# One ring of eight PSUM banks in the FFN, absolute values on ScalarE, and an alternating order of the down-weight groups

**Profiler page.** The page is one execution under the profiler, slowest core; times in us unless marked ns, Lnnn a source line. Parts: engine busy times, 40 slices in busy tenths (PEclk is TensorE's granted clock), DMA queues, the critical chain, the costliest instruction groups (busy, mean ns, idle before and its releaser), DMA issues.

```text
span 2310.8 us, 31538 instructions; the slowest of 8 cores (2294.6 to 2310.8 us)
## 1 busy us (share of the span) xinstructions
PE 1804.0 (78%) x10416; PEld 626.1 (27%) x10416; DVE 1603.1 (69%) x1745; ACT 1380.3 (60%) x1472; POOL 57.7 (2%) x79
## 2 busy tenths in 40 slices
PE   1578878888888888888888885786687677777777
PEld 0233322222222222222222221232232233332333
DVE  3566557677666676666767667748588888888793
ACT  4444478888989998989898897865422111111200
POOL 0000010000000000000000010000000000000000
PEclk9799989999999999999999998999799998998989
DMA  9633254221311322222212145010232242333224
GB/s 273 140 107 78 51 174 156 70 83 61 92 55 54 82 60 74 79 65 61 65 61 83 61 107 173 29 42 22 70 108 93 91 139 99 110 127 109 91 91 137
DMA packets 124267, 215.10 MB, mean 93 GB/s; under 512 B 68304, under 2 KB 68432, under 8 KB 120528
## 3 DMA queue, kind: packets, MB, share of 16 engines
q1 hardware_dynamic: 93696, 149.12, 20.4%
q0 software_dynamic: 30128, 59.77, 9.6%
q10 hardware_dynamic: 288, 4.19, 0.6%
HBM read 186.98 MB, written 34.47 MB: 96 GB/s over the span
## 4 chain that ended last, share of the span: by engine, by line
PE 29%; DVE 19%; ACT 18%; DVEq 15%; issue 11%; DMA 6%; SPq 1%; ACTq 1%; POOL 0%; POOLq 0%
ACT pb L572 16%; PE s_ps L1138 6%; PE pv_ps L1156 5%; PE aux L1086 4%; PE sm_ps L1164 3%; PE gu_ps L1254 3%; DVEq L995 3%; DVE qt L997 2%; DVEq L959 2%; DVE hq L1013 2%; DMA xs<-x 2%; DVEq L711 2%; DMA wv<-wqkv 1%; PE pj_ps L1216 1%; PE pj_ps L1254 1%
## 5 line engine op out<-in xcount | busy, mean ns | idle before, releaser
L572 ACT ACTIVATE pb<-s_ps,negc 128x1024 bf16<-128x1024 f32 x1024 | 1064.3, 1113 | 152.8 <-PE s_ps L1140 145.6
L1138 PE MATMUL s_ps<-qb,kb 64*128 64x512 bf16 x1024 | 380.7, 386 | 142.0 <-ACT pb L572 130.6
L1140 PE MATMUL s_ps<-qb,kb 64*128 64x512 bf16 x1024 | 387.6, 393 | 0.0
L1156 PE MATMUL pv_ps<-pb,vb 128*64 128x512 bf16 x2048 | 326.4, 399 | 17.1 <-DVE so L837 16.4
L1086 PE MATMUL aux<-h,wqk 128*128 128x512 bf16 x768 | 233.2, 394 | 42.6 <-DVE nall L736 42.6
L611 ACT ACTIVATE qa<-qt 128x2048 bf16<-128x2048 f32 (+1 forms) x32 | 57.7, 1803 | 303.6 <-DVE qt L982 303.6
L1254 PE MATMUL pj_ps<-h2q,wgu 128*128 128x512 bf16 x704 | 180.4, 415 | 70.1 <-DVE hq L1013 69.8
L1254 PE MATMUL gu_ps<-h2q,wgu 128*128 128x512 bf16 x704 | 179.0, 413 | 49.4 <-DVE hq L1013 49.2
L1164 PE MATMUL sm_ps<-pb,ones 128*32 128x512 bf16 x2048 | 207.8, 396 | 0.0
L1276 PE MATMUL dn_ps<-hq,wd 128*128 128x512 bf16 x704 | 167.2, 398 | 42.1 <-DMA wd<-wq_dr 40.0
L1138 PEld LDWEIGHTS s_ps<-qb,kb 64*128 64x128 bf16 x1024 | 90.7, 93 | 397.9 <-issue 395.1
(11 more groups left out here) (131 smaller groups left out, 2099.0 us busy)
## 6 DMA issues: line engine op xcount, KB each, us to landing
wgu<-wq_dr SPq DMA_DIRECT2D x44, 1024.0 KB, 4.9
wd<-wq_dr SPq DMA_DIRECT2D x41, 512.0 KB, 4.5
xs<-x SPq DMA_DIRECT2D x8, 2048.0 KB, 11.4
wtile<-wmod POOLq DMA_DIRECT2D x16, 1024.0 KB, 5.5
wq_dr<-wout SPq DMA_DIRECT2D x32, 512.0 KB, 3.5
wtile<-wgate POOLq DMA_DIRECT2D x11, 1024.0 KB, 8.3
wtile<-wup POOLq DMA_DIRECT2D x11, 1024.0 KB, 6.5
wtile<-wdown POOLq DMA_DIRECT2D x10, 1024.0 KB, 7.1
```

Of the source, the lines that this page charges most:

```text
L572: e.activation(pbuf[G % NPB][:], s_ps[G % 2][:], AF.Exp, bias=negc[pp % 2][:], scale=0.125).then_inc(s_E, 1)
L1138: e.matmul(s_ps[G % 2][:, 0:512], kb[u][0:64, P * kt:P * (kt + 1)], qb[u][0:64, QS * qs:QS * (qs + 1)], start=True, stop=True, tile_positi ...
L1140: e.matmul(s_ps[G % 2][:, 512:1024], kb[u][64:128, P * kt:P * (kt + 1)], qb[u][64:128, QS * qs:QS * (qs + 1)], start=True, stop=True, tile ...
L1156: e.matmul(pv_ps[64 * hi:64 * hi + 64, :], vb[pp % 2][:, kt + u, 64 * hi:64 * hi + 64], pbuf[(G + u) % NPB][:, QS * hi:QS * (hi + 1)], sta ...
```

**Starting point.**

| | before |
|---|---|
| time, median of 3 runs | 2313.37 us (2310.91 to 2314.17) |
| the profiled execution: its time | 2312.31 us |
| its span in the profile (slowest core) | 2310.8 us |
| TensorE matmul busy | 1804.0 us (78%) |
| VectorE busy | 1603.1 us (69%) |
| ScalarE busy | 1380.3 us (60%) |
| DMA moved | 215.10 MB, 93 GB/s mean |

**Reference program.**

```
mod = silu(c) @ wmod            -> sa, ca, ga, sb, cb, gb   (ga, gb clamped away from 0)
h = layernorm(x) * (1 + ca) + sa
x = x + ga * attention(h)                       # qkv, softmax, projection + bias
h = layernorm(x) * (1 + cb) + sb
x = x + gb * ffn(h)

ffn(h): hq = fp4(h); t = silu(hq @ fp4(w_gate).T) * (hq @ fp4(w_up).T)
        return fp4(t) @ fp4(w_down).T
fp4(v): per block of 16: s = max(max|v| / 6, 1e-12)
        nearest of {0, .5, 1, 1.5, 2, 3, 4, 6} to |v| / s, times sign(v) * s
```

**Patch.**

- PSUM: gate, up and down tiles take banks in the order of use from one ring of eight; each product waits for the last reader of the bank that it is about to write.
- `absolute`: ScalarE writes |v| of a piece into `qa`; before, VectorE did that as the first of five steps of `scales` (a bitwise AND). `scales` now has four steps. `qa` has three buffers, and the absolute values of piece i are made once piece i-3 has been rounded.
- Down weights: the order in which the four groups are multiplied is (3,0,1,2), (0,1,2,3), (2,3,0,1), (2,0,1,3) for outputs m % 4 = 0, 1, 2, 3; before, it was always (0,1,2,3). The reloads follow that order, on one semaphore for each group.
- Room: `xsq` shares the buffers of `sq`, the reciprocals go into the free `qa`, and two constants live only in the early phases.

```diff
-        size = {"n": 2, "f": 5, "b": 3}
+        size = {"n": 2, "f": 4, "b": 3}
...
+        def begin(slot):
+            while ready and (ready[0] < 3 or ("b", ready[0] - 3) in ends):
+                i = ready[0]
+                if pieces[i][0] == "x" and not all(("n", k) in ends for k in ((pieces[i][1],) if pieces[i][1] < 2 else range(4, 8))):
+                    break
+                beside.setdefault(slot, []).append(("abs", ready.pop(0)))
...
             if not run:
                 ends[item] = slot
+                if item[0] != "b":
+                    beside.setdefault(slot, []).append(({"n": "mod", "f": "mag"}[item[0]], item[1]))
+                begin(slot)
...
+    ring = gu_x + pj_ps + dn_ps
+    DN_ORDER = ((3, 0, 1, 2), (0, 1, 2, 3), (2, 3, 0, 1), (2, 0, 1, 3))
...
+    def banks():
+        at, tenant, gu, dn = 0, [None] * 8, [], []
+        for kind, q in STAGES:
+            for i in range((FIC if kind == "up" else KC) * q, (FIC if kind == "up" else KC) * (q + 1)):
+                width = 2 if kind == "up" else 1
+                old = [tenant[(at + k) % 8] for k in range(width)]
+                (gu if kind == "up" else dn).append(
+                    (at % 8, max([n + 1 for k, n in filter(None, old) if k == "up"], default=0),
+                     max([n + 1 for k, n in filter(None, old) if k == "down"], default=0)))
+                for k in range(width):
+                    tenant[(at + k) % 8] = (kind, i)
+                at += width
+        return gu, dn
...
 # ScalarE
+        def absolute(i):
+            kind, k, n, w, c0, m = PIECES[i]
+            if kind == "x":
+                e.wait_ge(s_h2, k + 1)
+            else:
+                e.wait_ge(s_mu, FIC * k + c0 + n)
+            if i >= 3:
+                e.wait_ge(s_h2q if PIECES[i - 3][0] == "x" else s_hq, NTH[i - 3] + 1)
+            e.activation(qa[i % 3][:, 0:n * w].rearrange("p (c n) -> p c n", c=n), place(i), AF.Abs).then_inc(s_ab, 1)
...
         def after(slot):
-            for k in MOD_AT.get(slot, ()):
-                modulate(k)
-            for i in MAG_AT.get(slot, ()):
-                magnitude(i)
+            for kind, i in BESIDE.get(slot, ()):
+                {"mod": modulate, "mag": magnitude, "abs": absolute}[kind](i)
...
 # VectorE, scales(i)
-            e.tensor_scalar(qa_i[b][:, 0:n * w // 2].rearrange("p (c n) -> p c n", c=n), src_i,
-                            0x7fff7fff, None, ALU.bitwise_and)
-            e.drain()
-            yield
+            e.wait_ge(s_ab, i + 1)
+            if n == 2:
+                e.drain()
...
 # TensorE, up
-                    if n >= 2:
-                        e.wait_ge(s_mu, n - 1)
+                    if mu:
+                        e.wait_ge(s_mu, mu)
+                    if res:
+                        e.wait_ge(s_res, res)
...
 # TensorE, down
-                    if m >= 4:
-                        e.wait_ge(s_res, m - 3)
-                    for g, (c0, n) in enumerate(HG):
+                    order = DN_ORDER[m % 4]
+                    for g in order:
+                        c0, n = HG[g]
...
                         if oc == 0:
                             e.wait_ge(s_hq, 6 * q + HP0[g + 1])
```

More of the change, by code:

```diff
@@ L75, in sems @@
         return [sem(f"{name}{i}") for i in range(n)]
-    ones1x = sb("ones1x", [1, P], F32)
-    ident = sb("ident_sb", [P, P], F32)
     mean128 = sb("mean128", [P, P], BF16)
@@ L121, in build @@
     with contextlib.ExitStack() as m1:
+        ones1x = sb("ones1x", [1, P], F32, m1)
+        ident = sb("ident_sb", [P, P], F32, m1)
         wv_sb = sb("wv", [P, KC, D], BF16, m1)
@@ L137, in build @@
     with contextlib.ExitStack() as m3:
+        sb("ones1x_again", [1, P], F32, m3)
+        sb("ident_again", [P, P], F32, m3)
         O = sb("O", [P, KC, T], BF16, m3)
@@ L152, in build @@
         with contextlib.ExitStack() as m6a:
+            sb("consts_again", [P, 2 * P], F32, m6a)
             sb("O_again", [P, KC, T], BF16, m6a)
             xb = [sb(f"xb{i}", [P, QS], BF16, m6a) for i in range(2)]
-            xsq = [sb(f"xsq{i}", [P, QS], BF16, m6a) for i in range(2)]
             rstd = [sb(f"rstd{i}", [P, QS], F32, m6a) for i in range(2)]
@@ L160, in build @@
         qt = [sb(f"qt{i}", [P, QN], F32, m6) for i in range(2)]
-        qa = [sb(f"qa{i}", [P, QN], BF16, m6) for i in range(2)]
+        qa = [sb(f"qa{i}", [P, QN], BF16, m6) for i in range(3)]
         qs_ = [sb(f"qs{i}", [P, 512], F32, m6) for i in range(2)]
-        rc = sb("rc", [P, 512], F32, m6)
-        silu_sb = sq
+        xsq = silu_sb = sq
         with contextlib.ExitStack() as m6s:
@@ L170, in build @@
         gu_x = [psum(f"gu_ps{i}", P, QS, m6) for i in range(2)]
-    h2q_i, hq_i, qa_i = h2q[:].bitcast(I32), [v[:].bitcast(I32) for v in hq], [v[:].bitcast(I32) for v in qa]
-    g_ps, u_ps = [gu_x[0], pj_ps[0]], [gu_x[1], pj_ps[1]]
+    ring = gu_x + pj_ps + dn_ps
     WP = ([(src[:, :, 256 * j:256 * (j + 1)], 8, 256, wq_dr[2 * j + u])
@@ L214, in build @@
     d_wg, d_wd = sems("d_wg", 2), sems("d_wd", 4)
-    s_qt, s_qa = sem("s_qt"), sem("s_qa")
+    s_qt, s_qa, s_ab, s_spr = sem("s_qt"), sem("s_qa"), sem("s_ab"), sem("s_spr")
     s_gu, s_si, s_mu, s_hq = (sem(n) for n in ("s_gu", "s_si", "s_mu", "s_hq"))
-    s_dc, s_dn, s_res, d_out = (sem(n) for n in ("s_dc", "s_dn", "s_res", "d_out"))
+    s_dc = sems("s_dc", 4)
+    s_dn, s_res, d_out = (sem(n) for n in ("s_dn", "s_res", "d_out"))
     def barrier(e, k):
@@ L239, in plan @@
     def plan():
-        pieces, order, count, ends = [], [], {}, {}
+        pieces, order, count, ends, beside, ready = [], [], {}, {}, {}, []
         queue, run, pending = [], [], []
-        size = {"n": 2, "f": 5, "b": 3}
+        size = {"n": 2, "f": 4, "b": 3}
         def push_x(k):
@@ L249, in push_x @@
             queue.append(("f", len(pieces) - 1))
+            ready.append(len(pieces) - 1)
         def push_h(q, g):
@@ L322, in plan, with place @@
                                      or (nk == "down" and pc[0] == "h" and pc[1] == nq)])
[L323 to L332, removed]
+        assert not queue and not pending and not run and not ready
+        return pieces, order, count, beside
+    PIECES, ORDER, COUNT, BESIDE = plan()
+    NTH = [sum(p[0] == PIECES[i][0] for p in PIECES[:i]) for i in range(len(PIECES))]
+    def place(i):
+        kind, k, n, w, c0, m = PIECES[i]
+        return h2q[:, :, w * k:w * (k + 1)] if kind == "x" else hq[k % 2][:, c0:c0 + n, w * m:w * (m + 1)]
+    def banks():
[11 more added lines that the diff above has]
+        return gu, dn
+    GU_AT, DN_AT = banks()
     def prog_sync(e):
@@ L428, in prog_sync @@
                     nxt = m + 1
[L430 to L433, removed]
+                    for g in DN_ORDER[m % 4]:
+                        per = HG[g][1] // 2
+                        if g < 3 and nxt < 4 * KC and nxt % (KC // per) == 0:
+                            if g == DN_ORDER[m % 4][-1]:
+                                e.wait_ge(s_dn, m + 1)
+                            else:
+                                e.wait_ge(s_dc[g], sum(DN_ORDER[i % 4][-1] != g for i in range(m + 1)))
                             e.dma_start(wd[g][:], wq_dr[WD0[g] + (nxt // (KC // per)) % per]).then_inc(d_wd[g], 16)
@@ L610, in magnitude @@
             e.wait_ge(s_qt, i + 1)
-            e.activation(qa[i % 2][:, 0:size], qt[i % 2][:, 0:size], AF.Abs, scale=4194304.0).then_inc(s_qa, 1)
+            e.activation(qa[i % 3][:, 0:size], qt[i % 2][:, 0:size], AF.Abs, scale=4194304.0).then_inc(s_qa, 1)
+        def absolute(i):
+            kind, k, n, w, c0, m = PIECES[i]
+            if kind == "x":
+                e.wait_ge(s_h2, k + 1)
+            else:
+                e.wait_ge(s_mu, FIC * k + c0 + n)
+            if i >= 3:
+                e.wait_ge(s_h2q if PIECES[i - 3][0] == "x" else s_hq, NTH[i - 3] + 1)
+            e.activation(qa[i % 3][:, 0:n * w].rearrange("p (c n) -> p c n", c=n), place(i), AF.Abs).then_inc(s_ab, 1)
         def after(slot):
-            for k in MOD_AT.get(slot, ()):
-                modulate(k)
-            for i in MAG_AT.get(slot, ()):
-                magnitude(i)
+            for kind, i in BESIDE.get(slot, ()):
+                {"mod": modulate, "mag": magnitude, "abs": absolute}[kind](i)
         for jj in range(KC * NQS):
@@ L633, in prog_scalar @@
                         e.wait_ge(s_mu, n - 1)
-                    e.activation(silu_sb[n % 2][:], g_ps[n % 2][:], AF.Silu).then_inc(s_si, 1)
+                    e.activation(silu_sb[n % 2][:], ring[GU_AT[n][0]][:], AF.Silu).then_inc(s_si, 1)
                     after(("g", n))
@@ L922, in spread @@
             e.wait_ge(s_rs2, qs + 1)
-            e.scalar_tensor_tensor(nmr[b][:], mean_ps[b][:], -1.0, rstd[b][:], ALU.mult, ALU.mult)
+            e.scalar_tensor_tensor(nmr[b][:], mean_ps[b][:], -1.0, rstd[b][:], ALU.mult, ALU.mult).then_inc(s_spr, 1)
             e.drain()
@@ L938, in normalise @@
```

(56 more changed lines are left out.)

**Outcome.** Change in run time: +1.2%.

The kernel became slower: 2342.09 us (median of 4 runs) against 2313.77 us for the kernel before, a ratio of 1.0118 with a 95% interval of 1.0102 to 1.0133, some 28 us. Some single executions ran with one half of the chip at a lower granted clock; the ratios leave them out, the medians don't.)

A forecast was written before the change was run, and what follows sets the result against it. VectorE was taken to bound the kernel from about 1720 to 2265 us, with TensorE setting the end in down 3. Terms: 2313 - 20 - 10 = 2283 us, stated as 2284; range 2264 to 2304 us.

The forecast's parts named there:

- the step removed from each piece saves 20 us: FFN, VectorE: one step fewer in each of 32 pieces, about 22 us, of which 20 counted in the FFN.
- what VectorE saves the end saves: From about 1720 to 2265 us VectorE bounds the kernel, so the 20 us were taken off the total.
- 10 of the 47 us of waits for silus go: Up stages: with seven steps every other scaling ends its slot's first step, hiding the magnitudes; 10 of 47 us saved.
- its way to the other side: Up slots: some 22 pieces each bring a new 2.6 us wait (57 us), ending near 2326 us; slower had chance 0.06.
- the new order of the groups nets zero: Down 3: at most some 10 us of shorter weight waits against 4.4 us of later matmuls, counted as zero net.
- the 4.4 us forecast: Down 3: output 24 begins with the last quantised group, putting 20 matmuls of 0.22 us behind the last piece.
- the shorter waits for weights that were to pay for it: Down 3: eight of 32 outputs share TensorE's 40.0 us of waits for down weights; at most some 10 us saved.
- the ring of banks is worth little: PSUM banks: the ring itself brings little, since VectorE rarely waits for TensorE; no size given.

**Why the prediction was wrong.**

The forecast was 2284 us and faster; the kernel takes 2342.09 us, against 2313.77 before. The main cause: a piece of quantising was cut from eight steps to seven, while the plan went on giving two steps to each up slot and three to each down slot. Before, the pieces filled the 248 places of up 0 to down 2 exactly. After, the same work comes earlier: VectorE's work in up 0, up 1 and down 0 rose by 24 us, and in up 3 and down 2 it fell by 44 us. The early stages, bound by VectorE, grew by 36.8 us; the five later ones together gave back only 12.3, since in up 3 and down 2 TensorE, with its waits for weights, set the pace. With the eighth step put back as a mere cut, not one operation more or less, the ratio to the kernel before went from 1.0118 to 1.0016: some 24 us.

- **That the step removed from each piece saves 20 us.** The size was right: VectorE's busy time fell from 1603.1 to 1582.8 us. The step that failed is the one behind it, that what VectorE saves the end saves, since VectorE bounds the kernel from 1720 to 2265 us. It bounded those stages because a plan kept it filled. The prediction counted seven steps to a piece, but used that for the order of ScalarE's passes alone; what it does to the plan it put at nothing, without a reason. At the start of up 3 the changed kernel has eight products in a row with no step between them, at TensorE's 3.46 us each, and VectorE idles 20.7 us.
- **That 10 of the 47 us of waits for silus go, since with seven steps to a piece fewer magnitudes stand in front of a silu.** Half right. Waits behind magnitudes fell, by 13.7 us (51.2 to 37.5). But the new absolute values put another pass of ScalarE in front of the same silus, for 19.9 us of new waits. The prediction named this mechanism as its way to the other side and sized it at 57 us; it is smaller, and isn't the main cause: with eight-step pieces and the full pass the kernel took 1.0016 (0.9987 to 1.0044) of the time before, so there it just ate up the saving, and with seven steps and the pass cut to an eighth of its columns still 1.0060. The pass takes 1.91 us on ScalarE, three times the 0.64 us that VectorE needed. The Trainium skill, page "ScalarE: Activation LUTs", section "What ACT_TABLE_LOAD costs", gives 186 ns and 0.833 ns an element for an activation with immediate scale and bias; for 2048 elements that is 1.89 us, an estimate by that page, and the trace agrees (1.91 us).
- **That the new order of the groups nets zero.** Nearly, by another way. With the ring and the order alone the kernel took 0.9997 of before, and the last two down stages 4.6 us more (102.7 against 98.1 us): VectorE waited 7.31 us for the output that starts with the last quantised group, 0.85 before, which is more than the 4.4 us forecast, and the shorter waits for weights that were to pay for it made down 3 only 1.4 us shorter. The other stages were some 3 us shorter together. In the change this price isn't paid: its pieces end earlier, 11 us before that output begins, and its last two down stages took 92.8 us.
- **That the ring of banks is worth little.** Right, by that same run, as far as ring and order can be told apart; the ring was not run alone. What the prediction didn't see is that the ring lets TensorE come earlier to a down stage, where it then waits for weights whose reload stands behind a store in the same queue. Those waits doubled (40.0 to 79.9 us). They cost next to nothing while VectorE had work, and some 15 us in the change, where it hadn't: with the stores in another queue the ratio fell to 1.0054. Whether any of that is the ring's isn't shown: without the ring and the order, but with the shorter pieces, the waits were 49.9 us and down 2 took as long (55.1 us against 54.5). The Trainium skill, page "Perfetto Trace Analysis", section "DMA Optimizations", says that it may make sense to give inputs one issuing engine and outputs another; the run with the stores in another queue agrees (1.0118 to 1.0054). The Trainium skill, page "Perfetto Trace Analysis", section "Matmul Optimizations", says to make sure that all eight PSUM banks are used. The kernel before used four in each stage, and the ring of eight, together with the new order, brought nothing here (0.9997), with every up stage within 1.2 us of before.
- **Not foreseen at all:** ahead of up 0, VectorE waits 6.56 us for the first absolute values, which ScalarE makes behind a modulation; of this 3.6 us remain at the first product (111.6 to 115.2 us). Without the absolute values that stretch took 111.2 us.

The terms, roughly: -20 for the steps, +13 to 14 for the length of the pass, +4 ahead of up 0 and +5 for the order at the end make +2 to 3 us, against 4 measured with eight-step pieces; the plan then adds 24, in which the waits for weights lie and from which the order's 5 are already taken off. That is 26 to 27 us, against 28 measured. The price of the pass was measured by shortening it, not removing it; the 4 and the 5 us are read from stages, and no run holds one of them alone.

**What to carry to other kernels.**

Where work is dealt out by a plan in steps, making a step vanish changes the plan as well as the work. Look at which places stay empty afterwards: if they are in stages where another engine sets the pace, the saving is lost, and what was pulled forward makes the bound stages longer. An engine that is idle 40% of the time, as ScalarE was here, isn't free: ask what stands behind the new pass in its order, and who waits for that. And keep waits of one kind (a store that waits for the slowest engine) out of the queue that feeds another.

**What the runs showed of the hardware.**

The absolute value of 2048 bf16 values a partition took 1.91 us on ScalarE and 0.64 to 0.69 us on VectorE, as a bitwise AND on 1024 int32 values. SyncE's queue, while its next store waited on a semaphore, held up the loads behind it: TensorE stood for 18.95 us in down 2, though it went on 4.3 us after the loads were issued (2244.59 to 2248.85 us). With the stores in GpSimd's queue TensorE's waits for these loads fell from 79.9 to 10.0 us.
